# A linear-attention block on eight cores: the high half of z moves from ScalarE to VectorE, its inverse roots from VectorE to GpSimd

## The chip, the cores and the metric

The kernel runs on the 8 cores of one Trainium2 chip. Each core has five engines with queues of their own: TensorE (PE), VectorE (DVE), ScalarE (ACT), GpSimd (POOL) and SyncE (SP), which here issues transfers. Instructions of one engine start in the order of its queue; between engines, and between an instruction and a later one of the same engine that needs its result, semaphores are waited for. The metric is the device time in microseconds of the slowest of the 8 cores. Nothing is exchanged between the cores.

## The reference

For each of 2 batches, x has 2048 tokens of 512 channels. Cut to what matters:

```python
xn = layer_norm(x, norm_g, norm_b)          # over the channels, eps 1e-5
q, k, v = xn @ Wq + bq, xn @ Wk + bk, xn @ Wv + bv      # 16 heads of 32
q = softmax(q, over a head's channels);  k = softmax(k, over the 2048 tokens)
ctx = einsum('bnhd,bnhl->bhdl', k, v);   y = einsum('bnhd,bhdl->bnhl', q, ctx)
scale, shift = split(silu(cond) @ emb_W + emb_b)
h = silu(layer_norm(y, sn_g, sn_b) * (1 + scale) + shift) @ out_W + out_b
out = x + cond * h
```

The softmax of k needs every token of a batch, so the four cores of a batch each work through all 2048 tokens for k and ctx, and through their own 512 tokens for q, y and the output.

## The kernel before

A core has its batch's 2048 tokens in 16 tiles of 128, its own quarter first. Two tiles are a pair (8 pairs, loaded together), four are a group (4 groups). For each tile z = (x - mean) / sqrt(var + eps) * 256 is made in float32 and split into two float16 parts, zh = float16(z) and zl = z - zh; weights are split in the same way, and a product is three float16 products (high by high, high by low, low by high) summed in PSUM.

The front of the program, around which the change lies, goes tile by tile over all engines:

- DVE takes the moments of a tile (`stats_x`, `aggregate_x`), and for a pair the inverse root of the variance by ten small dependent instructions on 128x2 values: a guess from the bits, two rounds of refinement, and -mean * root (`chain_x`, lines 638 to 666; the last raises `x_stat_ready`). All eight pairs need one.
- ACT makes z from x with root and -mean * root as scale and bias (`normalise_tile`, L385), and copies it to float16 as zh (L396 for a tile of the first eight, L408 for a pair of the others).
- POOL subtracts: zl = z - zh (L296 for a tile, L302 for a pair).
- PE turns zh and zl, 128x128 each (`turn_z`, L1061), into one of two PSUM banks; ACT copies a bank to zT (`keep_zT`, L419). The bank of tile t is free for tile t+2 after that.
- PE forms kT for a group and a block j of 128 channels from 12 products (`part_k`, L1075). The first group is done in two halves as its tiles come (`first_group_k`), with the turns of tiles 4 to 7 and the products of a bias (L1068) between its blocks. Groups 1 to 3 follow in `product_k`, with the turn of one tile of the next group ahead of each block. Group 1 waits for all tiles up to 7 in zT.
- ACT copies kT from PSUM (`keep_k`, L424), DVE takes its maximum (`column_max`, L683).

Between these DVE has other work in its queue: the sizes of the weights, by which they are scaled to powers of two (`size_part`, `size_weight`, `spread_size`; PE spreads a size over the partitions, L1135), the high and low parts of Wk and Wq (L779, L784, L792), and sums of biases (`sum_columns`; `t_bias` ends at L723, and PE spreads it at L1146 during group 2). After group 3 come the q products (L1047), the exponentials of k, turned by transfers, the products of z with them (L1120), and the tail with y and the output.

The order on each engine is the order in which the program is written; `PAIR_AT` (L679) puts the moments of pairs 4 to 7 at places (group, block) of DVE's queue. SP's queue loads x of pairs 6 and 7 into the ring slots of pairs 2 and 3, once these have been read.

Of the kernel before, what the change touches and what calls it, by code (L numbers as in the profile page):

```python
# [22 lines left out]
P = 128  # L23
# [12 lines left out]
def linear_attention_block(nc, x, chunk_rows, bias_rows, cond, out_b, Wq, Wk, Wv, emb_W, out_W, out):  # L36
# [26 lines left out]
    with ExitStack() as ctx:  # L63
# [7 lines left out]
        half_col = sb("half_col", [P, 1])  # L71
        head_mask = sb("head_mask", [P, P])
# [128 lines left out]
        def turned(h, j):  # L201
# [7 lines left out]
            x_stats x_aggr x_step x_stat_ready z_ready zh_first zl_first zh_ready zl_ready zT_turned zT_ready k_done k_ready  # L209
# [13 lines left out]
        def _(sp):  # L223
            def load_x(g):
                if g >= NO + RING:

                    sp.wait_ge(S["z_ready"], 2 * (g - RING) + 2)
                sp.dma_start(x_of(g), x_v[g]).then_inc(x_in[g], 16)
# [48 lines left out]
        def _(pool):  # L277
# [7 lines left out]
            pool.tensor_copy(ident16[:, :], ident[:, :]).then_inc(S["const_ready"], 1)  # L285
            pool.memset(half_col[:, :], 0.5).then_inc(S["mask_ready"], 1)
# [5 lines left out]
            pool.wait_ge(S["mask_ready"], 2 + HC)  # L292

            def low_z_first(t):
                pool.wait_ge(S["zh_first"], t + 1)
                pool.tensor_tensor(zl[:, t, :], z_sb[:, t // 2 % 2, t % 2, :], zh[:, t, :], ALU.subtract).then_inc(  # L296
                    S["zl_first"], 1)

            def low_z(g):

                pool.wait_ge(S["zh_ready"], g - FIRST // 2 + 1)
# [46 lines left out]
            pool.wait_ge(S["cols_ready"], 1)  # L348
            for t in range(FIRST):
                low_z_first(t)  # L350
            for g in range(FIRST // 2, NP):
                low_z(g)
# [24 lines left out]
        def _(act):  # L377
# [10 lines left out]
            def first_z(t):  # L388
# [6 lines left out]
                act.wait_ge(S["z_ready"], t + 1)  # L395
                act.activation(zh[:, t, :], z_sb[:, t // 2 % 2, t % 2, :], ACT.Copy).then_inc(S["zh_first"], 1)  # L396

            def make_z(g):
# [8 lines left out]
                act.wait_ge(S["z_ready"], 2 * g + 2)  # L407
                act.activation(zh[:, 2 * g:2 * g + 2, :], z_sb[:, g % 2, :, :], ACT.Copy).then_inc(S["zh_ready"], 1)  # L408
# [63 lines left out]
            for t in range(TG, FIRST):  # L472
                first_z(t)
            for h in range(GR):
                for j in range(C):
                    if h == 0:
                        keep_k(h, j)
                    if h + 1 < GR:
                        keep_zT(TG * (h + 1) + j)
                    if h > 0:  # L480
                        keep_k(h, j)
# [64 lines left out]
        def _(dve):  # L546
# [75 lines left out]
            chained = [0]  # L622

            def chain_x(first, end):

                t = slice(first, end)
                half, x0, tmp = half_v[:, t], root[:, t], root_t[:, t]

                def step(ins):
                    chained[0] += 1  # L630
                    ins.then_inc(S["x_step"], 1)

                def former():
                    dve.wait_ge(S["x_step"], chained[0])

                def halve():
                    dve.wait_ge(S["x_aggr"], end)
                    step(dve.tensor_scalar(half, mv[:, t, 1], EPS, 0.5 / (LAST * Z_SCALE) ** 2, ALU.add, ALU.mult))

                def guess():  # L640
                    former()
                    step(dve.tensor_scalar(x0.bitcast(I32), half.bitcast(I32), -0.5, float(GUESS), ALU.mult, ALU.add))

                def square():
                    former()
                    step(dve.tensor_tensor(tmp, x0, x0, ALU.mult))  # L646

                def square_half():
                    former()
                    step(dve.tensor_tensor(tmp, tmp, half, ALU.mult))  # L650

                def cubic():
                    former()
                    step(dve.scalar_tensor_tensor(out=tmp, in0=tmp, scalar=-5 / 3, in1=tmp, op0=ALU.add, op1=ALU.mult))

                def cubic_root():
                    former()
                    step(dve.scalar_tensor_tensor(out=x0, in0=tmp, scalar=5 / 4, in1=x0, op0=ALU.add, op1=ALU.mult))

                def newton_root():  # L660
                    former()
                    step(dve.scalar_tensor_tensor(out=x0, in0=tmp, scalar=-2 / 3, in1=x0, op0=ALU.add, op1=ALU.mult))

                def finish():
                    former()
                    dve.scalar_tensor_tensor(out=nmr[:, t], in0=mv[:, t, 0], scalar=-1.0, in1=x0, op0=ALU.mult,  # L666
                                             op1=ALU.mult).then_inc(S["x_stat_ready"], 1)

                return [halve, guess, square, square_half, cubic, cubic_root, square, square_half, newton_root, finish]

            def chain_of_pair(g):
# [4 lines left out]
                for step in chain_x(2 * g, 2 * g + 2):  # L676
                    step()

            PAIR_AT = {(0, 0): 4, (0, 1): 5, (0, 3): 6, (1, 1): 7}  # L679
# [117 lines left out]
            stats_x(1)  # L797
# [4 lines left out]
            for step in chain_x(0, 2):  # L802
                step()
# [13 lines left out]
            for step in chain_x(2, 4):  # L817
                step()
# [531 lines left out]
```

## Time and profile before

The time before is 175.78 us, the median of 2 runs (175.76 and 175.81). The profiled execution took 176.79 us; the span of its slowest core, core 1, is 175.0 us from the first to the last instruction, and those of the others are 172.5 to 174.0 us.

| engine | busy us | share of the span | instructions |
|---|---|---|---|
| PE | 144.4 | 83% | 833 |
| DVE | 133.5 | 76% | 314 |
| ACT | 87.8 | 50% | 143 |
| POOL | 55.7 | 32% | 50 |

The chain of work that ended last is PE for 64% of the span and DVE for 27%. Rows of a timeline give the start and the length of an instruction, or of several of one line together (x4), and in brackets how long the engine had been idle before, and what ended that. A span on POOL is rough. A slice of the page's overview is a fortieth of the span, 4.375 us; PEclk is the clock granted to TensorE in tenths of its full 2.4 GHz.

### The profile page before, as it was taken

To read this page: it belongs to the slowest core of one execution; us is meant where nothing else is said; L and a number is where in the kernel's file an instruction comes from. 1 tells how busy PE (TensorE), PEld (TensorE's weight loads), DVE (VectorE), ACT (ScalarE), POOL (GpSimd) and SP (SyncE) were. 2 spreads that over 40 slices of the span, in tenths; PEclk is the share of its full clock that TensorE was granted. 3 is DMA by queue.
4 is the path that set the end of the run, shared out by engine and by line. 5 is a ranking of instruction groups with operands and counts; after the bars stand their busy time and mean duration, and the time that the engine had idled before them with its cause. 6 is when DMAs were issued, how large, how long until landed. Compare 5 with 4: busy or idle time off the path is not lost.

```text
span 175.0 us, 2357 instructions; the slowest of 8 cores (172.5 to 175.0 us)
## 1 busy us (share of the span) xinstructions
PE 144.4 (83%) x833; PEld 83.6 (48%) x833; DVE 133.5 (76%) x314; ACT 87.8 (50%) x143; POOL 55.7 (32%) x50
## 2 busy tenths in 40 slices
PE   0023897983829999999999999999999999839992
PEld 0022686882224555444444444645445578824561
DVE  0699999999995597999978899894374353797662
ACT  2065737899602789551888778101904010256610
POOL 4050515404400055039303599991000000005340
PEclk9999999999675999999999999999999999985899
DMA  4999931299940000070066870660480000000033
GB/s 144 245 318 315 295 132 30 101 253 160 114 181 4 2 2 0 0 224 19 0 120 120 102 137 5 120 120 4 87 152 0 0 0 4 0 4 0 0 120 120
DMA packets 21967, 16.42 MB, mean 94 GB/s; under 512 B 17315, under 2 KB 17603, under 8 KB 21956
## 3 DMA queue, kind: packets, MB, share of 16 engines
q1 hardware_dynamic: 21904, 16.26, 38.2%
q8 instruction: 6, 0.10, 0.2%
q14 instruction: 5, 0.04, 0.1%
q10 hardware_dynamic: 52, 0.02, 0.0%
HBM read 11.03 MB, written 1.05 MB: 69 GB/s over the span
## 4 chain that ended last, share of the span: by engine, by line
PE 64%; DVE 27%; issue 3%; DMA 3%; ACT 1%; SPq 0%; ACTq 0%
PE ps L1120 24%; PE ps L1075 18%; PE ps L1047 6%; DVE bn L616 4%; PE ps L1252 3%; DVE size_c L753 3%; DMA x_own<-in_x 3%; DVE wk L792 3%; DVE root_t L650 2%; DVE root_t L646 2%; PE ps L1214 2%; PE ps L1061 2%; PE ps L1243 2%; PE ps L1306 2%; PE ps L1259 1%
## 5 line engine op out<-in xcount | busy, mean ns | idle before, releaser
L1075 PE MATMUL ps<-zT,wk 128*128 128x512 f16 (+1 forms) x240 | 50.4, 371 | 3.6 <-ACT zT L419 3.6
L1120 PE MATMUL ps<-zT,zh 128*128 128x512 f16 x128 | 38.1, 379 | 0.0
L1075 PEld LDWEIGHTS ps<-zT,wk 128*128 128x128 f16 x240 | 25.2, 108 | 24.2 <-issue 5.0
L1120 PE MATMUL ps<-zT,zl 128*128 128x512 f16 x64 | 24.3, 379 | 0.0
L702 DVE TENSOR_TENSOR raw_c<-z_sb,raw_c 128x512 f16<-128x512 f32 x16 | 16.7, 1060 | 6.6 <-ACT raw_c L446 6.4
L419 ACT ACTIVATE zT<-ps 128x1024 f16<-128x1024 f16 x16 | 16.2, 1017 | 9.8 <-PE ps L1061 9.8
L373 POOL TENSOR_TENSOR raw_a<-kT,raw_a 128x256 f16<-128x256 f32 x8 | 5.9, 740 | 43.4 <-DVE kT L987 38.8
L1120 PEld LDWEIGHTS ps<-zT,zh 128*128 128x128 f16 x128 | 12.5, 99 | 13.7
L424 ACT ACTIVATE kT<-ps,inv_k 128x512 f32<-128x512 f32 x16 | 10.9, 683 | 13.8 <-PE ps L1075 13.8
L302 POOL TENSOR_TENSOR zl<-z_sb,zh 128x1024 f16<-128x1024 f32 x4 | 9.0, 2238 | 25.5 <-ACT zh L408 25.5
L296 POOL TENSOR_TENSOR zl<-z_sb,zh 128x512 f16<-128x512 f32 x8 | 9.7, 1210 | 22.7 <-ACT zh L396 22.5
L1061 PE MATMUL ps<-ident,zh 128*128 128x128 f16 x64 | 6.9, 236 | 11.9 <-POOL zl L296 8.2
L683 DVE TENSOR_REDUCE k_max<-kT 128x1 f32<-128x512 f32 x16 | 10.7, 676 | 4.5 <-ACT kT L424 4.5
L446 ACT ACTIVATE raw_c<-z_sb 128x512 f16<-128x512 f32 x16 | 10.1, 630 | 4.3 <-DMA zT<-raw_c 3.8
L1061 PEld LDWEIGHTS ps<-ident,zh 128*128 128x128 f16 x64 | 5.1, 106 | 14.7 <-issue 8.1
L441 ACT ACTIVATE z_sb<-kT,m_neg 128x512 f32<-128x512 f32 x16 | 11.4, 710 | 0.6 <-DVE m_neg L696 0.6
L1047 PE MATMUL ps<-wq,zT 128*128 128x512 f16 x48 | 10.7, 379 | 0.0
L385 ACT ACTIVATE z_sb<-x_ring,nmr,root 128x512 f32<-128x512 f32 x12 | 9.3, 812 | 1.7 <-DVE nmr L666 1.7
L345 POOL TENSOR_SCALAR wv<-wv,cols 128x512 f32<-128x512 f32 x4 | 7.6, 1900 | 7.6 <-DVE t_bias L723 7.6
L1120 PEld LDWEIGHTS ps<-zT,zl 128*128 128x128 f16 x64 | 6.3, 98 | 7.6
L1252 PE MATMUL ps<-wo,raw_a 128*128 128x512 f16 x24 | 7.9, 477 | 1.9 <-DVE raw_a L993 1.7
L454 ACT ACTIVATE x_ring<-ps 128x512 f32<-128x512 f32 x4 | 2.3, 596 | 14.2 <-PE ps L1130 14.2
(137 smaller groups left out, 246.5 us busy)
## 6 DMA issues: line engine op xcount, KB each, us to landing
x_ring<-in_x SPq DMA_DIRECT2D x6, 512.0 KB, 9.7
raw_a<-in_Wk SPq DMA_DIRECT2D x4, 256.0 KB, 6.4
raw_b<-in_Wq SPq DMA_DIRECT2D x1, 1024.0 KB, 12.6
wv<-in_Wv SPq DMA_DIRECT2D x1, 1024.0 KB, 16.6
raw_c<-in_emb_W SPq DMA_DIRECT2D x1, 1024.0 KB, 9.6
raw_a<-in_emb_W SPq DMA_DIRECT2D x1, 1024.0 KB, 11.4
raw_b<-in_out_W SPq DMA_DIRECT2D x1, 1024.0 KB, 6.7
out_own<-z_sb SPq DMA_DIRECT2D x3, 256.0 KB, 2.4
```

Of the source, the lines that this page charges most:

```text
L296: pool.tensor_tensor(zl[:, t, :], z_sb[:, t // 2 % 2, t % 2, :], zh[:, t, :], ALU.subtract).then_inc(S["zl_first"], 1)
L419: act.activation(zT_of(t), ps16[:, T_BANK + t % 2, :].rearrange("p (s j t) -> p s j t", s=2, j=C), ACT.Copy).then_inc(S["zT_ready"], 1)
L424: act.activation(kT[:, j, h * W:(h + 1) * W], ps[:, K_BANK + j, :], ACT.Identity, scale=inv_k[:, 0:1]).then_inc(S["k_ready"], 1)
L441: act.activation(ek[:, n % ES, :], kT[:, j, h * W:(h + 1) * W], ACT.Exp, bias=m_neg[:, j:j + 1], accum_out=s_part[:, j, h:h + 1]).then_inc ...
L446: act.activation(eT[:, n % ES, 0, :], ek[:, n % ES, :], ACT.Copy).then_inc(S["eh_ready"], 1)
L683: dve.tensor_reduce(k_max[:, j, h:h + 1], kT[:, j, h * W:(h + 1) * W], AX.X, ALU.max).then_inc(S["kmax_done"], 1)
L702: dve.tensor_tensor(eT[:, n % ES, 1, :], ek[:, n % ES, :], eT[:, n % ES, 0, :], ALU.subtract).then_inc(S["el_ready"], 1)
L1047: last = pe.matmul(ps[:, bank, :], part(j), w[:, s, j, :], start=(n == 0), stop=(n == 3 * C - 1))
L1061: last = pe.transpose(ps16[:, T_BANK + t % 2, (s * C + i) * P:(s * C + i + 1) * P], z[:, t, i * P:(i + 1) * P], ident16[:, :])
L1075: last = pe.matmul(ps[:, K_BANK + j, first:end], wk[:, s, i, j * P:(j + 1) * P], zT[:, zT_slot(h), sz, i, first:end], start=(begins and i ...
L1120: last = pe.matmul(ps[:, G_BANK + c, :], z[:, t, c * P:(c + 1) * P], e[:, s, t % TG, :], start=(t == 0 and n == 0), stop=(t == 2 * NP - 1 ...
L1252: pe.matmul(ps[:, y_bank(t), :], silu_of(0, t, j), wo[:, s, j, :], start=(j == 0 and s == 0), stop=False)
```

## The change

ACT no longer copies z to zh. DVE computes zh from x itself, one `tensor_scalar` a tile with root and -mean * root as its two scalars (`high_z`, L654 of the changed program), beside ACT's float32 z; POOL's subtraction waits for both. The ten instructions of `chain_x` leave DVE; POOL computes the root of a pair in four (`root_x`): the scaled variance, -mean, the power of -0.5, the product. The moments of a pair are taken about one pair ahead of their use on DVE, and on POOL the root of the next pair stands ahead of the subtraction of this one from pair 4 on. On ACT the copies of tiles 4 and 5 out of PSUM stand ahead of z of tiles 6 and 7, and in groups 1 and 2 `keep_zT` stands ahead of `keep_k` as before, now in the first group too. PE spreads the size of Wq one block later, and DVE's work on Wq comes one block later. SP waits for zh too before it refills a ring slot.

```diff
             def low_z_first(t):
-                pool.wait_ge(S["zh_first"], t + 1)
+                pool.wait_ge(S["z_ready"], t + 1)
+                pool.wait_ge(S["zh_ready"], t + 1)
...
-            for t in range(FIRST):
-                low_z_first(t)
+            def root_x(g):
+                t = slice(2 * g, 2 * g + 2)
+                pool.wait_ge(S["x_aggr"], 2 * g + 2)
+                pool.tensor_scalar(half_v[:, t], mv[:, t, 1], EPS, 1.0 / Z_SCALE ** 2, ALU.add,
+                                   ALU.mult).then_inc(S["x_step"], 1)
+                pool.tensor_scalar(root_t[:, t], mv[:, t, 0], -1.0, None, ALU.mult).then_inc(S["x_step"], 1)
+                pool.wait_ge(S["x_step"], 2 * g + 1)
+                pool.tensor_tensor(root[:, t], half_v[:, t], minus_half[:, :].broadcast_to([P, 2]),
+                                   ALU.pow).then_inc(S["x_root"], 1)
+                pool.wait_ge(S["x_root"], g + 1)
+                pool.wait_ge(S["x_step"], 2 * g + 2)
+                pool.tensor_tensor(nmr[:, t], root_t[:, t], root[:, t], ALU.mult).then_inc(S["x_stat_ready"], 1)
...
                 normalise_tile(t)
-                act.wait_ge(S["z_ready"], t + 1)
-                act.activation(zh[:, t, :], z_sb[:, t // 2 % 2, t % 2, :], ACT.Copy).then_inc(S["zh_first"], 1)
...
-            for t in range(TG, FIRST):
-                first_z(t)
+            first_z(4)
+            first_z(5)
+            keep_zT(4)
+            first_z(6)
+            keep_zT(5)
+            first_z(7)
...
+            def high_z(g):
+                dve.wait_ge(S["x_stat_ready"], g + 1)
+                for t in (2 * g, 2 * g + 1):
+                    dve.tensor_scalar(zh[:, t, :], x_of(g)[:, t % 2, :], root[:, t:t + 1], nmr[:, t:t + 1], ALU.mult,
+                                      ALU.add).then_inc(S["zh_ready"], 1)
...
-            PAIR_AT = {(0, 0): 4, (0, 1): 5, (0, 3): 6, (1, 1): 7}
+            PAIR_AT = {(0, 0): 5, (0, 2): 6, (1, 0): 7}
...
                     if (h, j) in PAIR_AT:
-                        chain_of_pair(PAIR_AT[h, j])
+                        pair_stats(PAIR_AT[h, j])
+                        high_z(PAIR_AT[h, j] - 1)
...
-                    if (h, j) == (1, 0):
+                    if (h, j) == (1, 1):
                         spread_size(1)
```

On DVE, at the weights of the first k products. Of the program before:

```order
L779 TENSOR_SCALAR wk<-raw_a,norm_top 128x512 x2
L620 BN_AGGR mv<-bn 128x2 x2
L638 TENSOR_SCALAR half_v<-mv 128x2
L642 TENSOR_SCALAR root<-half_v 128x2
L646 TENSOR_TENSOR root_t<-root 128x2
L650 TENSOR_TENSOR root_t<-root_t,half_v 128x2
L654 SCALAR_TENSOR_TENSOR root_t<-root_t 128x2
L658 SCALAR_TENSOR_TENSOR root<-root_t,root 128x2
```

Of the change, from the same place on:

```order
L763 TENSOR_SCALAR wk<-raw_a,norm_top 128x512 x2
L654 TENSOR_SCALAR zh<-x_own,root,nmr 128x512 x2
L645 BN_STATS bn<-x_ring 128x6 x2
L649 BN_AGGR mv<-bn 128x2 x2
L776 SCALAR_TENSOR_TENSOR wk<-raw_a,norm_top,wk 128x512 x4
L654 TENSOR_SCALAR zh<-x_ring,root,nmr 128x512 x2
L645 BN_STATS bn<-x_ring 128x6 x2
L649 BN_AGGR mv<-bn 128x2 x2
L806 SCALAR_TENSOR_TENSOR silu<-silu_t,cols 128x4
L654 TENSOR_SCALAR zh<-x_ring,root,nmr 128x512 x2
```

The small chain is gone, and each pair's two zh stand after the moments of that pair and some other work, but for pair 3, whose moments and zh have only one instruction (silu) between them.

On POOL, before, ahead of and at its subtractions (zl):

```order
L291 MEMSET head_mask 32x32 x4
L296 TENSOR_TENSOR zl<-z_sb,zh 128x512 x8
L302 TENSOR_TENSOR zl<-z_sb,zh 128x1024 x4
L345 TENSOR_SCALAR wv<-wv,cols 128x512 x4
L314 TENSOR_TENSOR x_ring<-x_ring,q_max 128x512 x4
```

Of the change, the first pair:

```order
L358 TENSOR_SCALAR half_v<-mv 128x2
L360 TENSOR_SCALAR root_t<-mv 128x2
L362 TENSOR_TENSOR root<-half_v,minus_half 128x2
L366 TENSOR_TENSOR nmr<-root_t,root 128x2
L301 TENSOR_TENSOR zl<-z_sb,zh 128x512 x2
```

Roots now stand among the subtractions: pair 0, then tiles 0 and 1, then the roots of pairs 1 and 2, tiles 2 and 3, and so on; six roots are ahead of the subtraction of pair 4, all eight ahead of that of pair 6.

On PE, at the start of group 1, before and then with the change:

```order
L1075 MATMUL ps<-zT,wk 128x512 x12
L1135 MATMUL ps<-diag,ones 128x128
L1061 MATMUL ps<-ident,zh 128x128 x4
L1061 MATMUL ps<-ident,zl 128x128 x4
L1075 MATMUL ps<-zT,wk 128x512 x12
```

```order
L1049 MATMUL ps<-zT,wk 128x512 x12
L1035 MATMUL ps<-ident,zh 128x128 x4
L1035 MATMUL ps<-ident,zl 128x128 x4
L1049 MATMUL ps<-zT,wk 128x512 x12
L1109 MATMUL ps<-diag,ones 128x128
```

The product that spreads a size stands after the second block's products where it stood after the first's.

## Rows read from the trace of the kernel before

**Rows 1.** The page's overview in 40 slices, DVE and granted clock.

```profile
DVE  0699999999995597999978899894374353797662
PEclk9999999999675999999999999999999999985899
```

**Rows 2.** The chain that ended last, from 51 us: start us, us, what.

```profile
51.09 0.30 DVE diag L748
...
52.23 0.85 PE ps L1061 x8
53.08 4.86 PE ps L1075 x12
57.94 0.45 PE ps L1061 x8
58.38 2.59 PE ps L1075 x12
...
73.12 1.10 PE ps L1146 x2
```

**Rows 3.** Timeline, first and last of pair 0's ten: start us, us, engine, line, operation.

```profile
6.73 0.17 DVE L638 TENSOR_SCALAR half_v<-mv 128x2 f32<-128x2 f32 x1
...
8.50 0.16 DVE L666 SCALAR_TENSOR_TENSOR nmr<-mv,root 128x2 f32<-128x2 f32 x1
```

**Rows 4.** Timeline, DVE instructions, small and long ones, and one POOL subtraction.

```profile
11.89 0.96 DVE L748 TENSOR_SCALAR diag<-ident,stat 128x128 f32<-128x128 f32 x1
...
28.26 1.12 DVE L658 SCALAR_TENSOR_TENSOR root<-root_t,root 128x2 f32<-128x2 f32 x1
...
39.56 2.12 POOL L302 TENSOR_TENSOR zl<-z_sb,zh 128x1024 f16<-128x1024 f32 x1 [4.32 <-ACT zh L408]
39.66 2.04 DVE L646 TENSOR_TENSOR root_t<-root 128x2 f32<-128x2 f32 x1
...
44.64 1.29 DVE L616 BATCH_NORM_STATS2 bn<-x_ring 128x6 f32<-128x512 f32 x2
...
46.17 1.00 DVE L638 TENSOR_SCALAR half_v<-mv 128x2 f32<-128x2 f32 x1
```

**Rows 5.** Timeline, PE's waits from 28 to 52 us and twelve products.

```profile
29.42 0.40 PE L1061 MATMUL ps<-ident,zh 128*128 128x128 f16 x4 [1.10 <-POOL zl L296]
...
42.52 0.40 PE L1061 MATMUL ps<-ident,zh 128*128 128x128 f16 x4 [2.80 <-ACT zT L419]
42.98 4.43 PE L1075 MATMUL ps<-zT,wk 128*128 128x512 f16 x12
...
51.43 0.80 PE L1135 MATMUL ps<-diag,ones 128*128 128x128 f32 x2 [4.02 <-DVE diag L748]
```

**Rows 6.** Timeline, DVE instructions on 128x512, and a subtraction beside one group.

```profile
14.97 0.88 DVE L779 TENSOR_SCALAR wk<-raw_a,norm_top 128x512 f16<-128x512 f32 x2
...
60.31 3.55 DVE L784 TENSOR_SCALAR wq<-raw_b,norm_top 128x512 f16<-128x512 f32 x4
61.23 2.34 POOL L302 TENSOR_TENSOR zl<-z_sb,zh 128x1024 f16<-128x1024 f32 x1 [14.08 <-ACT zh L408]
...
64.38 1.40 DVE L792 SCALAR_TENSOR_TENSOR wq<-raw_b,norm_top,wq 128x512 f16<-128x512 f32 x2
...
72.36 0.68 DVE L723 TENSOR_TENSOR t_bias<-t_bias,bias_in_row 1x512 f32<-1x512 f32 x1
```

**Rows 7.** Tile zl, its POOL lines: ns of one, smallest, median, largest.

```profile
L296 POOL TENSOR_TENSOR zl<-z_sb,zh x8: 1151/1153/1476, 10.4 to 34.1; 128x512 f16<-128x512 f32 x8
L302 POOL TENSOR_TENSOR zl<-z_sb,zh x4: 2121/2232/2368, 39.6 to 67.3; 128x1024 f16<-128x1024 f32 x4
```

**Rows 8.** Timeline, POOL's small memsets and its slowest 128x512.

```profile
2.20 0.64 POOL L291 MEMSET head_mask<- 32x32 f32 x4
...
77.29 7.55 POOL L345 TENSOR_SCALAR wv<-wv,cols 128x512 f32<-128x512 f32 x4 [7.61 <-DVE t_bias L723]
```

**Rows 9.** Timeline, ACT's copies ahead of group 1.

```profile
39.39 0.67 ACT L424 ACTIVATE kT<-ps,inv_k 128x512 f32<-128x512 f32 x1
...
41.43 1.03 ACT L419 ACTIVATE zT<-ps 128x1024 f16<-128x1024 f16 x1
```

More of the change, by code:

```diff
@@ L471, in _ @@
             keep_zT(3)
[L472 to L473 removed]
+            first_z(4)
[4 more added lines that the diff above has]
+            first_z(7)
             for h in range(GR):
                 for j in range(C):
[L476 to L478 removed]
+                    if h + 1 < GR and (h, j) not in ((0, 0), (0, 1)):
                         keep_zT(TG * (h + 1) + j)
[L480 to L481 removed]
+                    keep_k(h, j)
                     if j % 2 == 1 and 2 * h + 4 + j // 2 < NP:
@@ L620, in aggregate_x @@
                 dve.bn_aggr(mv[:, t, :], bn6[:, t % TG, :]).then_inc(S["x_aggr"], 1)
[L622 to L669, printed above, removed]
@@ L797, in _ @@
             stats_x(1)
+            aggregate_x(0)
+            aggregate_x(1)
             dve.wait_ge(S["prm_turned"], 1)
             dve.tensor_copy(cols[:, :], ps[:, SMALL_BANK, PRM_AT:PRM_AT + NR]).then_inc(S["cols_ready"], 1)
-            aggregate_x(0)
-            aggregate_x(1)
-            for step in chain_x(0, 2):
-                step()
-            dve.wait_ge(S["const_ready"], 4)
-            dve.wait_ge(S["cols_ready"], 1)
             for j in range(C):
@@ L808, in _ @@
                 size_part(raw_a, j, j + 1)
+                if j == 0:
+                    high_z(0)
+            dve.wait_ge(S["const_ready"], 4)
+            dve.wait_ge(S["cols_ready"], 1)
             size_weight(0, True)
-            stats_x(2)
-            stats_x(3)
+            pair_stats(1)
             scale_weight(0, inv_k)
@@ L814, in _ @@
             high_weight_k(1)
-            aggregate_x(2)
-            aggregate_x(3)
-            for step in chain_x(2, 4):
-                step()
-            stats_x(4)
-            stats_x(5)
+            high_z(1)
+            pair_stats(2)
             low_weight(wk, raw_a, 0, S["wk_hi"], S["wk_lo"], 0, 2)
@@ L823, in _ @@
             low_weight(wk, raw_a, 0, None, S["wk_lo"], 2, C)
-            aggregate_x(4)
-            aggregate_x(5)
-            for step in chain_x(4, 6):
-                step()
+            high_z(2)
+            pair_stats(3)
             dve.wait_ge(S["silu_t_ready"], 1)
@@ L830, in _ @@
                                      op0=ALU.add, op1=ALU.mult).then_inc(S["silu2_ready"], 1)
-            stats_x(6)
-            stats_x(7)
-            aggregate_x(6)
-            aggregate_x(7)
-            for step in chain_x(6, 8):
-                step()
+            high_z(3)
+            pair_stats(4)
             for h in range(GR):
```

37 lines of the change are left out of this document (26 added, 11 removed).

## The prediction

> **What bounds the kernel now.** I read the chain of waits first. From 53 us on it is PE without a break worth naming; before 51 us nearly every step of it is DVE. In the overview by slices DVE is at 9 tenths or more in most slices up to the twelfth, and in slices 11 to 13 (about 44 to 57 us) the clock granted to TensorE is down to 5 to 7 tenths [rows 1]. So the front, where z is made, is DVE's, and PE's saturated stretch starts when DVE lets it.
>
> The timeline shows how. Group 1 of k starts at 42.52 us after a wait of 2.80 us for the last copy of zT, and after its first block PE stands 4.02 us for the size of Wq, which DVE reaches only at 51 us [rows 5]. In that weak stretch the clock falls to its lower level, 1.2 of 2.4 GHz: twelve products take 4.43 and 4.86 us, where the next twelve take 2.59 [rows 2, 5]. From 57.94 us PE's blocks follow each other at full clock; the bias product at 73.12 us comes as soon as DVE has the sum (L723, 72.36 + 0.68 = 73.04 us) [rows 2, 6]. DVE is thus level with PE again there, and whatever starts PE earlier must also bring that sum earlier. I therefore make two sums, DVE's and PE's, up to this bias product, and the later one counts.
>
> **The change on DVE, up to the sum at 73.04 us.**
>
> - Removed: eight chains of ten small instructions. Pair 0's lasts from 6.73 to 8.50 + 0.16 = 8.66 us, 1.93 us [rows 3]; eight are 15.4 us.
> - Removed with them: time in which such an instruction was held. One of 0.16 us took 2.04 us, from 39.66 to 41.70 us, while a POOL subtraction ran from 39.56 to 41.68 us [rows 4]. There are six such (1.12, 1.14, 1.11, 1.13, 2.04 and 1.00 us, the first and the last in the rows): 7.5 us less 6 x 0.16, 6.5 us.
> - The diagonal for the size of Wk was held the same way (0.96 us; its like at 51.09 us takes 0.30) [rows 2, 4]. The first zl now comes earlier, ahead of it: 0.7 us less.
> - Added: 16 `high_z`. The same form, float32 in SBUF to float16 with one scalar from memory, takes 0.88 us for two, 0.44 each [rows 6]. A second scalar is new. The bounds are 0.44 and 0.70 us, the latter from the two-tensor form (1.40 us for two). I take 0.44, the nearest form: 7.0 us; the other end adds 4.2 us.
> - Added: `high_z` being held. Four of the like form beside a subtraction took 3.55 instead of 4 x 0.44 = 1.76 us, so one meeting costs 1.8 us [rows 6]. A pair's subtraction starts only after that pair's `high_z`, and the next pair's `high_z` has two moments between that are not held: two took 1.29 us from 44.64 us, beside the very subtraction that held the instruction at 46.17 us [rows 4]. I count two meetings, 3.6 us; the bounds are none and eight.
> - Added: waiting for the root on POOL. Its small instructions: memsets that wait for each other take 0.64 us for four, 0.16 each [rows 8]; the subtractions, 1.15 us at 512 and 2.12 us at 1024 elements, leave 0.18 us at none [rows 7]. No row shows a power. It is bounded by 0.18 us, as if it were any other, and by 1.89 us, POOL's slowest instruction on 128x512 (7.55 us for four) [rows 8]. I take 0.5 us: the nearest rows in size are the small ones, and some work on top is likely. A root is then 0.16 + 0.16 + 0.5 + 0.18 = 1.0 us. Most pairs have more than that on DVE between moments and `high_z`; pairs 0 and 3 have next to nothing: 2 x 1.0 = 2.0 us.
>
> Sum: -15.4 - 6.5 - 0.7 + 7.0 + 3.6 + 2.0 = -10.0 us, and the bias sum is there at 63.0 us.
>
> On the holding, the rows say that it depends on whether a subtraction happens to run. The Trainium skill (GPSIMD Engine Reference, section Specifications) states it as a property: GpSimd shares its SBUF interfaces with VectorE and contends with those VectorE instructions that run in a two-port mode or read two SBUF tensors. `high_z` is of the first kind by the doubled rate of its row, so the rule speaks against this edit: taken at its worst, every pair is held, and the sum would be +0.8 instead of -10.0 us. I keep the two meetings, as moments kept their length beside one.
>
> **The change on ACT and PE.** ACT loses eight copies of one tile and four of a pair; it was not the bound, so this pays only where a copy to zT stands behind it. Ahead of group 1, of the 2.80 us only one kT (0.67 us) and the copy itself (1.03 us) remain behind the last turn [rows 5, 9]; the wait of 1.10 us for tile 4's zl gets shorter with `high_z` and z side by side [rows 5]. Group 1 can start between 42.52 us, if nothing is won, and 42.52 - 2.80 - 1.10 = 38.6 us; I take 39.0, since the blocks of the first group are also closer together when the copies of tiles 4 and 5 come early. From there to the bias product stand seven blocks of 0.45 + 2.59 us and the size product of at most 0.80 us: 7 x 3.04 + 0.8 = 22.1 us [rows 2, 5], if the clock stays up. With the size product one block later, DVE has 3 us more for it; at a start of 39.0 us it is asked for at 45.1 us, and DVE, which had it at 51.4, has it near 43 (seven chains, 14 `high_z` and the other terms: -13.5 - 6.5 - 0.7 + 6.2 + 3.6 + 2.0 = -8.9 us). PE is then ready for the bias at 61.1 us, 1.9 us ahead of DVE. So DVE's sum decides, and a start of group 1 up to 40.9 us would change nothing.
>
> Behind the bias product nothing is edited, and the queues keep their order: it all moves by 10.0 us. The second x transfers (pairs 6 and 7) wait for zh too, which is earlier than zh was; their cover is the several us until the moments. The wait that SP gains has nothing urgent behind it.
>
> 175.78 - 10.0 = **165.8 us**. The profiled execution itself took 176.79 us at a span of 175.0; the median shown lies 1.0 us below it, and a profile of the change should read about 166.8 us, span 165.
>
> **The rivals.**
>
> A, slower: GpSimd's power is long. For: its row is missing, and one POOL instruction can take 1.89 us [rows 8]. Against: two elements a partition are little. All eight roots are ahead of pair 6's subtraction in POOL's queue, each in series between moments and both halves of z; what it takes over 0.5 us counts up to eight times. It decides against the change from 0.5 + 10.0 / 8 = 1.75 us on; at 1.89 us the time is 176.9, at 3 us 165.8 + 8 x 2.5 = 185.8 us.
>
> B, no gain: the held `high_z`. If all eight pairs meet a subtraction, 8 x 1.8 = 14.4 instead of 3.6 us: 176.6 us. For: POOL now has its roots in the same stretch, and may hold DVE with these as well. Against: the order sets moments between.
>
> C, half the gain kept from PE: the wait of about 1.9 us for the bias lets the clock fall, as it did around 43 us after 2.80 us of waiting. Two blocks there cost 4.43 and 4.86 instead of 2.59 us each, 4.1 us in all [rows 2, 5]: 169.9 us. Against: PE would have been busy for 20 us before it.
>
> **How the numbers follow.** Forecast 165.8 us, chance 0.55, its own range 161.5 to 168: the low end has no meeting (-3.6) and DVE no longer the bound, so that PE's 1.9 us and a start at 38.6 limit it; the high end has `high_z` at half the way to its upper bound. C: 0.20. A: 0.13, mostly above 177 us. B: 0.12, spread from 172 to 177. The measurement tells about 2% from no change, so the lines are at 172.3 and 179.3 us. Faster: 0.55 + 0.20 less a little of C with a slower power, 0.72. Slower: most of A, 0.12. Same: 0.16. The range goes from 161.5 to 175: it takes in forecast, C and half of B, and leaves out A and the rest.
>
> **What would show it.** Right: `high_z` near 0.44 us where no subtraction runs; the power under 1 us; no held instruction of 0.16 us left in the front; the size product without a wait of 4 us; group 1 at about 39 us; the bias product about 63 us, waiting for DVE; full granted clock from 40 us on. Wrong: a power over 1.7 us and DVE waiting at `high_z` in most pairs (A); `high_z` at 1 us and more in most pairs (B); twelve products at 4 us and more behind the bias product (C). If PE waits at group 1 for something other than DVE's and POOL's z, such as the copies of ACT, the sums here miss a bound.

## The result

The changed kernel takes 166.06 us in the median of 11 runs, the kernel before 176.21 us in 10 runs beside it: a ratio of 0.9424, with a 95% interval from 0.9389 to 0.9458, 10.2 us less. In some executions the cores of a die run at a lower granted clock; all ratios here leave those out, and of one experiment (extra_tail) none was left.

The profiled execution took 165.75 us, with a span of 164.0 us on its slowest core, core 5 (161.4 to 164.0 us), against 176.79 and 175.0 us before.

### The profile page after: what moved, and what is told of

The parts are those of the page before. It is cut to its first block, busy times and chain, and to the rows that moved or that the text cites. A ratio compares the mean times of both kernels' runs of the same rounds, so it can differ in the third digit from the quotient of the medians.

```text
span 164.0 us, 2337 instructions; the slowest of 8 cores (161.4 to 164.0 us)
## 1 busy us (share of the span) xinstructions
PE 138.4 (84%) x833; PEld 81.7 (50%) x833; DVE 124.4 (76%) x250; ACT 78.9 (48%) x131; POOL 67.8 (41%) x83
## 4 chain that ended last, share of the span: by engine, by line
PE 61%; DVE 17%; ACT 6%; DMA 5%; issue 5%; POOL 3%; SPq 2%; DVEq 0%; ACTq 0%; POOLq 0%
PE ps L1094 25%; PE ps L1049 13%; DMA x_own<-in_x 5%; PE ps L1226 4%; PE ps L1021 3%; DVE wq L776 3%; PE ps L1188 2%; DVE bn L645 2%; PE ps L1217 2%; PE ps L1035 2%; ACT kT L452 2%; DVE zh L654 2%; PE ps L1280 2%; PE ps L1233 2%; DVE k_max L667 2%
## 5 line engine op out<-in xcount | busy, mean ns | idle before, releaser
L1049 PE MATMUL ps<-zT,wk 128*128 128x512 f16 (+1 forms) x240 | 45.1, 344 | 4.6 <-ACT zT L447 4.6
L1049 PEld LDWEIGHTS ps<-zT,wk 128*128 128x128 f16 x240 | 23.7, 101 | 21.9 <-ACT zT L447 4.8
L1094 PEld LDWEIGHTS ps<-zT,zh 128*128 128x128 f16 x128 | 12.5, 99 | 13.7
L654 DVE TENSOR_SCALAR zh<-x_ring,root,nmr 128x512 f16<-128x512 f32 x12 | 11.5, 1002 | 1.9 <-POOL nmr L366 1.9
L308 POOL TENSOR_TENSOR zl<-z_sb,zh 128x1024 f16<-128x1024 f32 x4 | 8.5, 2128 | 4.4 <-ACT z_sb L417 4.4
L320 POOL TENSOR_TENSOR x_ring<-x_ring,q_max 128x512 f32<-128x512 f32 x4 | 5.3, 1332 | 11.9 <-DVE q_max L720 11.9
```

Source lines behind the costliest of these rows:

```text
L654: dve.tensor_scalar(zh[:, t, :], x_of(g)[:, t % 2, :], root[:, t:t + 1], nmr[:, t:t + 1], ALU.mult, ALU.add).then_inc(S["zh_ready"], 1)
L1049: last = pe.matmul(ps[:, K_BANK + j, first:end], wk[:, s, i, j * P:(j + 1) * P], zT[:, zT_slot(h), sz, i, first:end], start=(begins and i ...
L1094: last = pe.matmul(ps[:, G_BANK + c, :], z[:, t, c * P:(c + 1) * P], e[:, s, t % TG, :], start=(t == 0 and n == 0), stop=(t == 2 * NP - 1 ...
```

## The profile after

From the page of the changed kernel: busy time by engine, and the overview in 40 slices (a slice is 4.1 us here) for DVE and the granted clock, the answer to [rows 1].

```profile
PE 138.4 (84%) x833; PEld 81.7 (50%) x833; DVE 124.4 (76%) x250; ACT 78.9 (48%) x131; POOL 67.8 (41%) x83
...
DVE  1579996999959999998798998952831915994942
...
PEclk9999999999999999999999999999999999985799
```

DVE lost 64 instructions and 9.1 us of work, POOL took 33 and 12.1 us. The dip of the clock to 5 to 7 tenths at 44 to 57 us is gone on this core, and PE is busy for 6.0 us less. DVE is still at 9 tenths for most of the first 22 slices.

PE's timeline at the places of [rows 5] and at the bias product:

```profile
38.07 0.38 PE L1035 MATMUL ps<-ident,zh 128*128 128x128 f16 x4 [0.93 <-ACT zT L447]
38.52 2.75 PE L1049 MATMUL ps<-zT,wk 128*128 128x512 f16 x12
...
44.14 0.39 PE L1109 MATMUL ps<-diag,ones 128*128 128x128 f32 x2
...
44.81 2.75 PE L1049 MATMUL ps<-zT,wk 128*128 128x512 f16 x12
...
61.60 1.12 PE L1120 MATMUL ps<-t_bias,ones 128*128 128x512 f32 x2 [1.89 <-DVE t_bias L707]
```

Group 1 starts 4.45 us earlier, its first twelve products run at full clock (2.75 instead of 4.43 us), the size product no longer waits, and the bias product has a wait of 1.89 us that it did not have. The whole way of PE to that product can be added up against the kernel before: the turn of tile 4 came at 29.42 us and now comes at 27.43 (-1.99); from there to group 1 it took 13.10 us and takes 10.64 (-2.46); from group 1 to the bias product 30.60 and now 23.53 us (-7.07), of which the wait for the size is -4.02 [rows 5], the new wait +1.89, and the rest, -4.94, the two blocks that ran at the lower clock [rows 2, 5]. Together -11.52 us, from 73.12 to 61.60 us. Behind it half a microsecond is lost again: the span is 11.0 us shorter.

DVE's timeline, first `high_z` of pairs 0, 2, 3 and 7, then what leads to the bias sum, and the first `keep_q`:

```profile
7.60 1.00 DVE L654 TENSOR_SCALAR zh<-x_own,root,nmr 128x512 f16<-128x512 f32 x2
...
20.68 2.65 DVE L654 TENSOR_SCALAR zh<-x_ring,root,nmr 128x512 f16<-128x512 f32 x2 [0.22 <-POOL nmr L366]
...
26.31 2.65 DVE L654 TENSOR_SCALAR zh<-x_ring,root,nmr 128x512 f16<-128x512 f32 x2 [1.52 <-POOL nmr L366]
...
48.32 0.69 DVE L667 TENSOR_REDUCE k_max<-kT 128x1 f32<-128x512 f32 x1 [1.77 <-ACT kT L452]
48.92 1.00 DVE L654 TENSOR_SCALAR zh<-x_ring,root,nmr 128x512 f16<-128x512 f32 x2
...
53.04 4.44 DVE L776 SCALAR_TENSOR_TENSOR wq<-raw_b,norm_top,wq 128x512 f16<-128x512 f32 x4
...
60.86 0.68 DVE L707 TENSOR_TENSOR t_bias<-t_bias,bias_in_row 1x512 f32<-1x512 f32 x1
...
81.40 0.75 DVE L715 SCALAR_TENSOR_TENSOR x_ring<-ps,inv_q,qb_row 128x512 f32<-128x512 f32 x1
```

Two things are to be seen. Two `high_z` take 1.00 us at pairs 0 and 7 and 2.65 us at pairs 2 and 3, where POOL has two subtractions beside them. And DVE is not late when group 1 is under way: at 48.3 us it waits 1.77 us for kT of the third block of group 1. Only from there on has it no pause, until about 80 us: the bias sum is ready at 61.54 us because 13.2 us of DVE's work stand behind that kT, not because of anything before.

POOL's timeline, the root of pair 3 and the subtraction behind it:

```profile
24.83 0.19 POOL L358 TENSOR_SCALAR half_v<-mv 128x2 f32<-128x2 f32 x1 [1.78 <-DVE mv L649]
25.10 0.22 POOL L360 TENSOR_SCALAR root_t<-mv 128x2 f32<-128x2 f32 x1
25.29 0.71 POOL L362 TENSOR_TENSOR root<-half_v,minus_half 128x2 f32<-128x2 f32 x1
26.08 0.19 POOL L366 TENSOR_TENSOR nmr<-root_t,root 128x2 f32<-128x2 f32 x1
26.22 2.44 POOL L301 TENSOR_TENSOR zl<-z_sb,zh 128x512 f16<-128x512 f32 x2
```

The power takes 0.71 us and a root 1.44 us from 24.83 to 26.27 us. Right behind it POOL starts the subtraction of the pair before, at 26.22 us, and DVE starts `high_z` of pair 3, which the same root released, at 26.31 us. The order on POOL makes them meet.

## The experiments

All are the changed kernel with one edit; ratios are to the kernel before, run on the same chip.

### The two halves of the change, each alone: act_zh and dve_chain

```diff
 act_zh, ACT:  normalise_tile(t)
+              act.wait_ge(S["z_ready"], t + 1)
+              act.activation(zh[:, t, :], z_sb[...], ACT.Copy).then_inc(S["zh_ready"], 1)
 act_zh, DVE: -high_z(g)
 dve_chain, DVE, behind the moments of a pair:
+              for step in chain_x(2 * g, 2 * g + 2): step()
 dve_chain, POOL: -root_x(g)
```

> One part of the change taken back: zh is copied from z by ACT again (8 copies of about 0.63 us and 4 of about 1.06 us in the front), and DVE has no high_z; the roots stay on GpSimd. Theory (the roots are the part that pays; zh on DVE is a cost there of 13.5 us, paid for out of the 22 us that the chains gave free): DVE has the bias sum some 14 us earlier than PE asks for it, the wait of 1.9 us at the bias product is gone, and what is lost is only the copies in series on ACT between z and zl, 0.6 us for a tile and 1.1 us for a pair, as far as they stand ahead of group 1: group 1 starts at 39 to 42 us, the time is 164 to 169 us. Rival (moving zh off ACT is what freed the front): ACT is the bound again, group 1 starts past 43 us and the time is 171 us or more.

Measured: 169.32 us, ratio 0.9609 (0.9555 to 0.9664). This is 0.3 us above the range of the theory, below the 171 us of the rival, and the theory's inner step fell: the wait at the bias product did not go. PE's rows of core 5 (span 163.5 us):

```profile
39.91 0.40 PE L1036 MATMUL ps<-ident,zh 128*128 128x128 f16 x4 [2.50 <-ACT zT L451]
...
63.47 1.12 PE L1121 MATMUL ps<-t_bias,ones 128*128 128x512 f32 x2 [1.92 <-DVE t_bias L708]
```

DVE has 11.3 us less to do (113.1 against 124.4 us busy), and the wait at the bias product is 1.92 us, in the changed kernel 1.89 us; it is 1.92 or 1.93 us on all eight cores, whether group 1 starts at 39.00 or at 40.80 us. From the start of group 1 to the bias product it is 23.56 us, in the changed kernel 23.53. On the slowest core, core 3, DVE waits for kT at each of the first three blocks of group 1; the rows are those of the second and the third:

```profile
49.79 0.69 DVE L668 TENSOR_REDUCE k_max<-kT 128x1 f32<-128x512 f32 x1 [2.28 <-ACT kT L456]
53.83 0.69 DVE L668 TENSOR_REDUCE k_max<-kT 128x1 f32<-128x512 f32 x1 [3.35 <-ACT kT L456]
```

So the sum hangs on PE's own start of group 1 and not on what DVE did before. That the wait is the same to 0.03 us is chance: on core 5 DVE has 12.5 instead of 13.2 us of work behind the kT of the third block, but that kT, which now stands behind more work on ACT, is with DVE 1.5 instead of 0.8 us after PE ends the block. The start of group 1 is some 2 us later, since ACT has the copies again, and on five of the eight cores PE goes on at the lower clock behind the wait of 2.5 us (twelve products in 5.07 to 5.29 us on four, in 4.44 us on core 1).

> The other part taken back: the ten small instructions of each pair's inverse root stand on DVE again, right behind the pair's moments; zh stays on DVE as tensor_scalar from x, and the orders of the engines stay. Theory (DVE's sum decides): 15.4 us of chains and about 6 us of held small instructions come back, the 1.9 us of waits for the root go, and the waits of DVE for k (some 2 us) and for x (some 2 us) take up part of it: the bias product is 13 to 20 us later, the time 178 to 186 us, above the kernel before, since DVE now has both the chains and zh. Rival (it is ACT's shorter work and PE's later size product that brought the gain): within 3 us of the changed kernel, 166 to 169 us.

Measured: a ratio of 0.999 (0.9924 to 1.0057), about 176 us: no gain is left, but the kernel is not slower than the one before either, which I had expected. PE's rows, the first two of core 6 and then one of core 0, the slowest:

```profile
43.51 0.59 PE L1081 MATMUL ps<-ident,zh 128*128 128x128 f16 x4 [5.18 <-POOL zl L308]
...
69.95 1.12 PE L1166 MATMUL ps<-t_bias,ones 128*128 128x512 f32 x2 [1.88 <-DVE t_bias L751]
```

```profile
69.82 2.08 PE L1166 MATMUL ps<-t_bias,ones 128*128 128x512 f32 x2 [3.21 <-DVE t_bias L751]
```

On core 6 group 1 starts 5.4 us later, and the bias product 8.4 us later, not 13 to 20. The wait for the sum is 1.88 us there, about 2.0 us on three other cores and 2.87 to 3.21 us on four. With the chains back DVE has hardly a wait left: on core 0 its timeline shows none from the arrival of x at 3.60 us to the sum, on core 6 one, of 0.23 us for kT at 56.68 us. So here DVE's whole work does set the sum, as the prediction says of the changed kernel, in which DVE still waits. Part of the work that came back only filled those waits, and so the bias product is less late than the theory says. The two halves do not add up. With the smaller edits in both, the roots on POOL alone bring 6.9 us (176.2 to 169.3), zh on DVE alone nothing, and zh on DVE once the roots are gone another 3.3 us.

### What holds high_z: one_input_zl

```diff
-pool.tensor_tensor(zl[:, t, :], z_sb[...], zh[:, t, :], ALU.subtract)
+pool.tensor_copy(zl[:, t, :], z_sb[...])
```

> GpSimd's subtraction zl = z - zh is replaced by a copy of z to zl in float16, with the same waits: an instruction with one input in the place of one with two. zl is then not the low half; all that follows works on other numbers of the same shape and type. Theory (high_z is held for as long as a two-input subtraction runs): no pair of high_z above 1.2 us (2.65, 2.65, 2.66 and 1.61 us in the changed kernel), the four low weights of Wk at 2.7 us and of Wq at 2.8 us, the bias sum at least 5.5 us earlier than PE asks for it, so no wait at the bias product; the time falls by the 1.9 us of that wait and by whatever group 1 starts earlier through the shorter copy, 0 to 2 us: 162 to 164.3 us. Rival (high_z is held by something else, the small instructions of the root for one, or is slow by itself at these places): the pairs keep 2.65 us, the time stays within 0.7 us of 166.06 us less the shorter copies.

Measured: 163.27 us, ratio 0.926 (0.922 to 0.93), for a kernel that leaves out the low half of z. DVE's `high_z` of pairs 2 to 4 and the low parts of Wq, and the copies of POOL nearest to them:

```profile
20.61 1.55 DVE L652 TENSOR_SCALAR zh<-x_ring,root,nmr 128x512 f16<-128x512 f32 x2 [0.21 <-POOL nmr L364]
25.14 1.00 DVE L652 TENSOR_SCALAR zh<-x_ring,root,nmr 128x512 f16<-128x512 f32 x2 [1.53 <-POOL nmr L364]
29.15 1.29 DVE L652 TENSOR_SCALAR zh<-x_ring,root,nmr 128x512 f16<-128x512 f32 x2 [0.19 <-POOL nmr L364]
...
51.92 3.33 DVE L774 SCALAR_TENSOR_TENSOR wq<-raw_b,norm_top,wq 128x512 f16<-128x512 f32 x4
```

```profile
20.52 1.36 POOL L301 CAST zl<-z_sb 128x512 f16<-128x512 f32 x2
26.27 1.31 POOL L301 CAST zl<-z_sb 128x512 f16<-128x512 f32 x2 [1.16 <-ACT z_sb L415]
```

Pair 3 has no copy beside it and takes 1.00 us; pair 2 has two, of 0.68 us each, and takes 1.55. The copy holds `high_z` too, only for less time than a subtraction of 1.2 us. My expectation that a single input frees DVE was wrong (two pairs stay above 1.2 us, the low parts of Wq at 3.33 instead of 2.8 us), and what DVE is held by is the work of POOL beside it: with that shorter, the hold is shorter at every place. Two effects account for 2.2 of the 2.9 us that the time falls: group 1 starts at 36.95 us (-1.12), and the low parts of Wq, in DVE's stretch without a pause, take 1.11 us less, so the wait at the bias product is 0.77 us.

The Trainium skill (SBUF — State Buffer, section SBUF: two separate sides) says that the port pair which GpSimd shares with VectorE is locked for a whole instruction, by whichever starts first. The rows here agree that the hold goes with the length of what runs beside: a pair that meets subtractions of 2.45 us in sum is 1.65 us longer, one that meets copies of 1.36 us 0.55 us.

### What a slower root costs: two_powers

```diff
+pool.tensor_tensor(root_2[:, t], half_v[:, t], minus_half..., ALU.pow).then_inc(S["x_extra"], 1)
+pool.wait_ge(S["x_extra"], g + 1)
 pool.tensor_tensor(root[:, t], half_v[:, t], minus_half..., ALU.pow)
```

> Each root on GpSimd computes its power twice, one after the other, the first into a scratch tile: 0.71 us more in series between moments and both halves of z, eight times. Theory (only the pairs whose high_z waits for the root pay, two to four of the eight, the others have DVE's work between): 1.4 to 2.9 us more, 167.4 to 169 us, as rows DVE's waits on nmr of 3 to 5 us in place of 1.9 us. Rival (the slope that the prediction gave to its slow-power case, all eight count): 8 x 0.71 = 5.7 us more, 171.7 us.

Measured: 170.99 us, ratio 0.9665 (0.9595 to 0.9734), 0.0241 x 176.2 = 4.2 us above the changed kernel. My theory was too low; the prediction's slope of eight is nearer: 4.2 / 0.71 is six roots, if all of it is the root's. Some of it can be the clock, which is down for a stretch on cores 4, 6 and 7 (0.81 or 0.93). Core 1 has none of that up to the bias product. PE's rows of core 1:

```profile
42.08 0.38 PE L1039 MATMUL ps<-ident,zh 128*128 128x128 f16 x4 [1.70 <-issue]
...
65.60 1.12 PE L1124 MATMUL ps<-t_bias,ones 128*128 128x512 f32 x2 [1.89 <-DVE t_bias L711]
```

Against core 5 of the changed kernel, group 1 starts 4.0 us later and the bias product 4.0 us later, with the same wait of 1.89 us. DVE waits for the root at five pairs, 1.25, 0.86, 0.98, 2.29 and 0.93 us: pairs 0 to 4, those whose z group 1 needs, each a link of one chain of moments, root, zh and zl. That pairs 5 to 7 cost nothing is argued from their place.

### Where DVE's time counts: extra_front, extra_tail and bias_later

```diff
+dve.tensor_reduce(xtra[:, :], raw_b[:, 0:2, :], AX.X, ALU.max, ...)
 extra_front: behind size_weight(1, True);  extra_tail: ahead of high_z(NP - 1)
 bias_later, PE:
-elif (h, j) == (2, 2): spread_bias(0)
+elif (h, j) == (2, 3): spread_bias(0)
```

> One instruction more on DVE, a maximum over 128x1024 of Wq into a scratch tile (1.2 us in its row), at the end of the first group, right behind the diagonal for the size of Wq (43.0 us), ahead of the last moments. Theory (in this stretch DVE is ahead of PE, it waits 1.77 us for k at 48.3 us): no change of the bias product or the time, 0 to 0.3 us more, and DVE's wait for k falls to about 0.5 us. Rival (the ledger of the prediction: what DVE does anywhere ahead of the bias sum counts in full): 1.2 us more, 167.3 us.

Measured: 165.90 us, ratio 0.9422 (0.9354 to 0.9491): no change. On core 2 DVE's wait for kT takes up most of the instruction (0.73 instead of 1.77 us), and the wait at the bias product stays. DVE, then PE:

```profile
48.01 0.69 DVE L668 TENSOR_REDUCE k_max<-kT 128x1 f32<-128x512 f32 x1 [0.73 <-ACT kT L453]
```

```profile
61.29 1.12 PE L1122 MATMUL ps<-t_bias,ones 128*128 128x512 f32 x2 [1.89 <-DVE t_bias L708]
```

> The same instruction of 1.2 us on DVE, now behind k_max of the third block of group 1 (48.9 us), ahead of the last high_z. Theory (from there to the bias sum DVE has no pause): PE's wait at the bias product grows from 1.89 to 3.1 us, the time by 1.2 us, 167.3 us, and more (up to 2 us on top) if the longer wait lets TensorE's clock fall. Rival (the waits later on, at q, take it up): 166.0 to 166.4 us.

Measured: 184.63 us, the median of six; as said at the result, this time is not compared. The trace shows the place of the cost. PE on core 7, whose clock stayed at 1.00 until 70 us, and TensorE's granted clock on core 0 in two stretches (us from and to, length, busy us of PE, PEld, DVE, ACT and POOL with their instructions, clock, DMA share, GB/s):

```profile
62.38 1.13 PE L1122 MATMUL ps<-t_bias,ones 128*128 128x512 f32 x2 [3.17 <-DVE t_bias L708]
```

```profile
38.00:61.00 23.00, 21.06 (x135) 11.00 (x132) 20.76 (x39) 15.35 (x20) 9.30 (x10) 1.00 0.47 82
61.00:70.00 9.00, 7.77 (x32) 3.70 (x33) 8.79 (x13) 2.20 (x3) 3.58 (x2) 0.81 0.39 118
```

The same instruction that cost nothing at 43 us makes the wait at the bias product 1.28 us longer at 49 us. Behind that wait of 3.17 us seven of the eight cores show a clock of 0.81 (61 to 70 us), and six of them stay near it (0.83 or 0.84 from 70 to 85 us, a mean of 0.86 to 0.87 over the span). That the longer wait is the cause is not shown by one kernel.

> On PE the product that spreads the first bias stands one block later, behind the last block of group 2. Theory (the sum is late because DVE works without a pause from k_max of the third block of group 1, 48.3 us, to past 80 us; the wait of 1.89 us at the bias product is only the first place at which PE feels it): PE runs its blocks 1.9 us earlier, but the third product of q then waits for keep_q(0), which DVE reaches at the same 81.4 us: a gain of 0 to 0.5 us, 165.5 to 166.1 us, with a new wait of 1.5 to 1.9 us of PE at about 80 us. Rival (as the prediction read it, one sum that is late and nothing behind it): the whole wait is won, 164.2 us.

Measured: 165.16 us, ratio 0.9369 (0.9311 to 0.9426); as a time not told apart from the changed kernel. The trace decides. PE on core 6, the first bias product and the third product of q:

```profile
62.15 1.02 PE L1120 MATMUL ps<-t_bias,ones 128*128 128x512 f32 x2
...
81.52 5.35 PE L1021 MATMUL ps<-wq,zT 128*128 128x512 f16 x24 [1.94 <-DVE x_ring L715]
```

The wait of 1.89 us has moved on to the next place at which PE needs DVE, as 1.94 us.

### The smaller edits: zT_late, size_early and stats_first

```diff
 zT_late, ACT:    first_z(4..7) ahead of the copies of tiles 4, 5; keep_k ahead of keep_zT in group 0
 size_early, PE: -if (h, j) == (1, 1): spread_size(1)
                 +if (h, j) == (1, 0): spread_size(1)
 stats_first, DVE:
-high_z(2); pair_stats(3); ...; high_z(3); pair_stats(4)
+pair_stats(3); high_z(2); ...; pair_stats(4); high_z(3)
```

> Only ACT's order is taken back: z of tiles 6 and 7 stand ahead of the copies of tiles 4 and 5 out of PSUM, and in the first group keep_k stands ahead of keep_zT, as in the kernel before. Theory (group 1 starts when ACT has the last of these copies, and what it starts later goes into the time one for one): the start moves from 38.07 to 39.5 to 41 us after a wait of 2.5 us or more, some cores lose another 1.7 to 2.3 us there to TensorE's lower clock; 167.5 to 170.5 us. Rival (the prediction: a start of group 1 up to 40.9 us changes nothing, as DVE's sum decides): 166.1 us.

Measured: 165.63 us, ratio 0.9404 (0.9359 to 0.9449): the order of ACT's copies brings nothing that the times tell apart, and my theory fell. Group 1 starts at 37.49 us on core 1 and at 38.37 on core 7, after waits of 0.41 and 0.93 us: with zh gone from ACT, either order is in time.

> On PE the product that spreads the size of Wq stands one block earlier again, behind the first block of group 1, as in the kernel before; DVE's order stays. DVE has the diagonal at 43.0 us, PE asks at 41.1 us. Theory (every microsecond that PE loses ahead of the third block of group 1 comes out at the end): a wait of 1.9 us there, the bias product at 63.5 us, the time 168 us, and up to 1.7 us more on cores whose clock falls. Rival (DVE's sum decides, PE has 1.9 us to give away): the wait at the bias product shrinks from 1.89 us to nothing instead, 166.1 us.

Measured: 168.83 us, ratio 0.9571 (0.9513 to 0.9629), 2.6 us above the changed kernel. PE on core 0:

```profile
42.25 0.49 PE L1109 MATMUL ps<-diag,ones 128*128 128x128 f32 x2 [1.77 <-DVE diag L732]
...
62.84 1.12 PE L1120 MATMUL ps<-t_bias,ones 128*128 128x512 f32 x2 [1.88 <-DVE t_bias L707]
```

The wait of 1.77 us comes on top of the 1.88 us, it isn't taken out of it: from the start of group 1 at 37.28 us to the bias product it is 25.56 us, in the changed kernel 23.53. PE has nothing to give away ahead of the third block of group 1. So the edit that looks smallest in the change, the size product one block later, brings about a quarter of its gain.

> On DVE the moments of pairs 3 and 4 stand ahead of high_z of pairs 2 and 3, instead of behind it. GpSimd can then take the root of the next pair and start the next subtraction earlier, and moments, which a subtraction does not lengthen, lie beside it in the place of high_z. Theory (the time hangs on when group 1 starts, and that on zl of tile 4, 27.4 us on PE): high_z of pairs 2 and 3 falls from 2.65 to 1.0 to 1.6 us, zl of tile 4 comes 1 to 2.5 us earlier, group 1 starts at 36.5 to 37.5 instead of 38.07 us, and the time falls by the same 0.6 to 1.5 us, to 164.5 to 165.5 us. Rival (DVE's ledger over the whole front counts, all its 3.3 us of held high_z): 162.8 to 163.5 us. Second rival (the copies of zT on ACT set the start of group 1): no change, 166.0 us.

Measured: ratio 0.948 (0.9424 to 0.9537), no gain. Pairs 2 and 3 fell to 1.82 and 0.97 us, but the turn of tile 4 on PE stayed at 27.57 us, and pair 4 now waits 2.64 us for its root on core 7. The hold went, and a wait for POOL came in its place; the step I had left out is that moments taken earlier do not bring the subtractions ahead of the root forward.

### A version that beats both: sum_late

```diff
 DVE: -(2, 1): sum_columns(t_bias[:, 1, :], [wv ...], ...)
      +behind low_e(12): the same
 PE:   spread_bias(0) behind block (2, 3); spread_bias(1) behind spread_size(2)
 ACT:  keep_bias(1) behind the high part of the output weight
 POOL: scale_value_weight() behind gate_residual()
```

> The stretch of DVE without a pause is relieved: the sum for the bias of V (3.5 us on DVE from 62.1 us, needed only for the context, past 130 us) moves to a gap of 4.1 us that DVE has at 108.8 us; its product on PE and its copy on ACT move behind the size of the output weight, GpSimd's scaling of Wv behind the residual's gate; the product of the first bias stands one block later, as in the run bias_later. Theory: neither the first bias nor keep_q(0) keeps PE waiting any more, the whole 1.89 us is won: 164.0 to 164.4 us. Rival (keep_q(0) hangs on k_max, exp and low_e of the last block, not on the sums): PE waits for q again, 165.5 us or more.

Measured: 163.06 us, ratio 0.9272 (0.9214 to 0.933), apart from the changed kernel's interval and 0.0152 x 176.2 = 2.7 us faster. PE on core 1 has no wait left between group 1 and the exponentials' products; the four blocks of group 3 and the q products follow at once:

```profile
37.65 0.38 PE L1034 MATMUL ps<-ident,zh 128*128 128x128 f16 x4 [0.93 <-ACT zT L447]
...
63.02 10.52 PE L1048 MATMUL ps<-zT,wk 128*128 128x512 f16 x48
73.38 10.74 PE L1020 MATMUL ps<-wq,zT 128*128 128x512 f16 x48
```

The gain reads more than the 1.89 us of the wait, but the interval, 1.0 us to either side, takes that in. Part of the relief is POOL's: without the scaling of Wv beside them, DVE's sums for the embedding take 1.28 and 2.60 us instead of 1.60 and 2.90 us. Which of the moved pieces brings how much was not run apart. In the changed kernel the clock fell behind that wait on two of the eight cores, here on none: the row of core 3 there, and that of core 1 here, with the columns as above.

```profile
61.00:70.00 9.00, 8.88 (x36) 4.22 (x37) 8.79 (x13) 2.61 (x4) 4.69 (x3) 0.81 0.37 118
```

```profile
61.00:70.00 9.00, 9.00 (x42) 4.07 (x40) 8.44 (x15) 3.54 (x7) 0.00 (x0) 1.00 0.32 117
```

> The same, and in addition the moments of pairs 3 and 4 ahead of high_z of pairs 2 and 3, as in the run stats_first. Theory: group 1 starts some 0.5 us earlier, as in that run, and now this comes out at the end: 0.3 to 0.6 us below the run sum_late, 163.5 to 164.0 us. Rival (the start of group 1 no longer counts once DVE's stretch is shorter): as sum_late.

Measured: 163.04 us, ratio 0.9258 (0.9215 to 0.93). Not told apart from sum_late; the cores of one run start group 1 up to 1 us apart (37.65 and 38.68 us in sum_late), more than the step looked for.

## Why the prediction came out as it did

The time was 165.8 us in the forecast and is 166.06 us; the reasons were right in part. That the numbers are 0.3 us apart is partly luck. The sum on DVE moved by 11.5 us, not 10.0; half a microsecond of it was lost behind; and the kernel before took 176.21 us in ten runs, not 175.78. Profiled, the changed kernel was to take 166.8 us and took 165.75 us.

**Right: what leaves DVE, and what PE gains first.** The chains and the held small instructions are gone. DVE has the diagonal at 43.0 us (forecast: near 43), the size product is asked for at 44.14 us (45.1) and does not wait, the clock stays up on the slowest core, and group 1 starts at 38.07 us (39.0).

**Missed: the price of high_z.** It was taken at 0.44 us, the price with one scalar from memory; it is 0.50, so 8.0 instead of 7.0 us. Of the meetings, two at 1.8 us were counted; there are three of 1.65 us and one of 0.61 us, 5.6 instead of 3.6 us. This is rival B for four of its eight pairs, 5.6 of its 14.4 us. Its argument against, that moments stand between, overlooked that the root of the next pair releases `high_z` just when POOL starts the subtraction behind it.

**Half right: the root.** The power takes 0.71 us (0.5 was taken) and a root 1.44 us (1.0). DVE's waits for it are 1.9 us in sum (2.0): 1.52 us at pair 3, as forecast a pair with next to nothing between, but 0.22 and 0.17 us at pairs 2 and 4 and none at pair 0. The root of pair 2 is longer than the others, 2.73 us from 17.92 to 20.65 us, as DVE's low parts of Wk stand beside it and hold POOL. Rival A's condition, a power past 1.75 us, was not met; its slope of 8 per microsecond reads as 6 in two_powers.

**Missed: terms of the ledger that were not in it.** To the bias sum DVE's busy time fell from 60.16 to 51.12 us and its idle time from 12.94 to 10.48 us, -11.5 in all, where -10.0 was forecast. The 3.0 us too little for `high_z` are more than made up by what was left out: the high parts of Wq and the low parts of Wk, held in the kernel before and not any more (3.55 to 1.67 and 4.52 to 2.71 us), less the low parts of Wq, held now (2.80 to 4.44 us), and waits for k that became 2.5 us shorter.

**Wrong: that DVE's ledger sets the sum.** This is the step that failed, though its number came out: "So DVE's sum decides, and a start of group 1 up to 40.9 us would change nothing". The wait of 1.9 us at the bias product was forecast and is 1.89 us, but it stands there for another reason. The third block of group 1 ends on PE at 47.56 us; from there PE needs 12.1 us for four more blocks and is at the bias product at 59.71 us, while ACT's copy of kT and the 13.2 us of DVE's work behind it need 14.0. With 11.3 us less work on DVE it is 1.92 us (act_zh), with 1.2 us more ahead of that kT 1.89 us (extra_front), with 1.2 us more behind it 3.17 us (extra_tail). And PE has no slack: 1.77 us lost ahead of it come out in full (size_early). DVE's work in the front counts only as far as it delays z of the tiles up to 7, and with them group 1. The kernel before shows the same in its timeline, in rows that the prediction did not read: DVE waits for kT twice ahead of the sum.

```profile
58.70 0.69 DVE L683 TENSOR_REDUCE k_max<-kT 128x1 f32<-128x512 f32 x1 [3.28 <-ACT kT L424]
...
68.75 0.69 DVE L683 TENSOR_REDUCE k_max<-kT 128x1 f32<-128x512 f32 x1 [1.06 <-ACT kT L424]
```

A ledger that adds all of an engine's work across such a wait counts work that the wait would swallow. It holds where there is no such wait, as in dve_chain.

**Rival C** came true on a smaller scale: behind the wait of 1.89 us two of eight cores run at 0.81 for a stretch, not the slowest one; sum_late shows none. Its price mixes two kinds of rows: 4.43 us is from the timeline, 4.86 and 2.59 us are from the chain; by the timeline alone the two blocks take 4.43 and 5.07 instead of 2.75 us, 4.0 us more.

**The range.** The low end of 161.5 us does not follow from its own reasons: 165.8 less the 1.9 us of PE and 0.4 us of an earlier start is 163.5 us.

The Trainium skill (GPSIMD Engine Reference, section Specifications) says that GpSimd contends with VectorE instructions in a two-port mode. By that, all eight pairs could have been held. The trace agrees for the four that met a subtraction; the other four took 0.98 to 1.00 us, and no subtraction was under way when they started.

## What to carry to other kernels

Before adding up what an engine does ahead of a deadline, look for its last wait on the engine that will be waiting: only the work behind that wait sets the deadline, and the work before it only as far as it delays that other engine. If there is no such wait, all of the work counts. A wait that is taken away at one place turns up at the next unless the queue behind it is shortened; here moving 3.5 us of work that is needed only past 130 us, and what hangs on it, brought what moving the waiting product alone did not. When two engines get in each other's way, look at which event releases both: an order that starts them with the same event makes them meet, here at pairs 2, 3 and 4.

## What the runs showed of the hardware

- A power of 128x2 values on GpSimd takes 0.71 us, its other small operations 0.19 to 0.23 us. Beside VectorE's low weights of Wk, with two tensors in SBUF, they are held in their turn: 0.60, 0.62 and, the power, 1.18 us. Beside `high_z` of pair 6 two small ones take 0.40 and 0.41 us, and there `high_z` keeps its 0.98 us.
- `tensor_scalar` from float32 to float16 with two scalars from memory takes 0.50 us on 128x512, with one 0.42 to 0.44 us.
- A copy with one input on GpSimd (0.68 us on 128x512) holds such an instruction too: two take 1.55 us beside two copies (one_input_zl).
- Waits of PE of 1.7 to 2.5 us ahead of a saturated stretch were followed by the lower clock on some cores and not on others of the same run (two_powers: twelve products in 4.44 us on core 6, 2.75 on core 1, after the same 1.70 us).
